# Two transformer layers with experts on one core: loads of the set-up, slots of the last expert, place of the last norm

### What does this kernel compute?

```python
x = _layernorm(x + windowed_attention(x))           # 16 heads of 16, window 64, rotary
x = _layernorm(x + channel_mix(x))                  # W_r, W_k, W_v, token shift
x = _layernorm(x + linear_attention(x))             # random features, 64 per head
x = _layernorm(x + block_forward(x))                # causal attention, then 8 experts

# block_forward, its end:
h2 = layernorm(x, ln2_g, ln2_b)
gates = softmax(flat @ Wgate)                       # top 2 of 8, capacity 1024 slots an expert
exp_in = zeros((E, capacity, d)).at[e_flat, p_eff].set(flat[t_flat], mode='drop')
hmid = gelu(einsum('ecd,edf->ecf', exp_in, W1) + b1[:, None, :], approximate=False)
exp_out = einsum('ecf,efd->ecd', hmid, W2) + b2[:, None, :]
moe = zeros((N, d)).at[t_flat].add(exp_out[e_flat, p_g] * gate[:, None])
return x + moe.reshape(Bb, Tt, d)
```

### What was edited?

The set-up awaits fewer loads, splits the first rows in two, and moves small loads to ScalarE's DMA queue; what is not needed at once is awaited later, in the long block. The last expert's slots are taken as a half and two quarters: hidden products, then values, of each in turn. The last norm moves into the experts' block; GpSimd computes its scales, ScalarE applies them to three tiles of four and VectorE to one.

```diff
 # set_up
         def _(sp):
-            sp.dma_start(u.src[:, :, :], ...).then_inc(loaded, 16)
-            for n in names:
-                sp.dma_start(made[n][:], a[n]).then_inc(loaded, 16)
+            sp.dma_start(u.id32[:, :], a["id32"]).then_inc(rows_in[0], 16)
+            for h in range(2):
+                sp.dma_start(u.src[:, 4 * h:4 * h + 4, :], x_rows[:, 4 * h:4 * h + 4, :]).then_inc(rows_in[h], 16)
+            sp.dma_start(u.rft[:, :].rearrange("p (j d) -> p j d", d=HD), a["rft"].unsqueeze(1).broadcast_to([64, P // HD, HD])
+                         ).then_inc(loaded, 16)
+            sp.dma_start(u.blocks[:, :], a["blocks"]).then_inc(loaded, 16)
             sp.dma_start(tables, a["tables"]).then_inc(loaded, 16)
-            for n in ("bk", "bv", "bo"):
-                sp.dma_start(made[n][:, :], ...).then_inc(loaded, 16)
-            for j in range(P // HD):
-                sp.dma_start(u.rft[:, HD * j:HD * j + HD], a["rft"]).then_inc(loaded, 16)
-            ...                      # slots, spare rows
+            for n in ("wqkv0", "cossin"):
+                sp.dma_start(made[n][:], a[n]).then_inc(first_weights, 16)
             sp.dma_start(u.y[:, :, :], ...).then_inc(early_in, 16)
-            sp.wait_ge(loaded, 16 * (count + 3))
             for n in LATER_WEIGHTS:
                 sp.dma_start(made[n][:], a[n]).then_inc(later, 16)
         def _(pe):
-            pe.wait_ge(loaded, 16 * (count + 3))
+            turn_tiles(pe, u.src, u, s, rows_in)
+            pe.wait_ge(loaded, 16 * count)          # count = 3
             pe.matmul(u.psum[:, 4, 0:P], u.rft[:, :], u.rft[:, :], start=True, stop=True).then_inc(gram, 1)
-            turn_tiles(pe, u.src, u, s)
         def _(act):
+            for n in LATER_SMALL:                   # 10 small ones
+                act.dma_start(made[n][:], a[n]).then_inc(later, 16)
+            for n in LATER_ROWS:                    # bk bv bo
+                act.dma_start(made[n][:, :], ...).then_inc(later, 16)
             take_turned(act, u.xa[:, :, 1:T + 1], u, s, 0)
+            act.dma_start(slots_dram..., a["empty"]).then_inc(later, 16)
+            for dram in (z_dram, x4_dram):
+                act.dma_start(dram[N:N + P, :], a["spare_rows"]).then_inc(later, 16)
 # the long block
+                    if t == 0 and not g:
+                        pe.wait_ge(first_weights, 32)
...
+                        if not b and not x[1]:
+                            dve.wait_ge(later, LATER_COUNT)
+                            dve.tensor_scalar(u.bk[:, :], u.bk[:, :], 1.0, None, ALU.add)
+                            chained(dve.tensor_scalar(u.bq_plus[:, :], u.bq[:, :], 1.0, None, ALU.add))
 # experts
+LAST_PARTS = ((0, BANK), (BANK, BANK + 2 * P), (BANK + 2 * P, CAP))
+def pieces_of(e):
+    return [(0, 1), (2, 3), (4, 5), (6, 7)] if e + 1 < E_ else [(0, 1), (2, 3), (4, 5), (6,), (7,)]
+def bank_of(e, t):
+    return t // 2 if e + 1 < E_ else 4 + t // 2 if t + 1 < CT else 0
+def hidden_order(e):
+    if e + 1 < E_:
+        return [(n, BANK * h, BANK * h + BANK) for n in range(NF) for h in range(2)]
+    return [(n, lo, hi) for lo, hi in LAST_PARTS for n in range(NF)]
...
+                parts = list(enumerate(hidden_order(e)))      # TensorE, the last expert
+                begun = 0
+                for part, whole in enumerate((pieces_of(e)[:2], pieces_of(e)[2:3], pieces_of(e)[3:])):
+                    ahead = min(NF * (part + 1) + 2, len(parts))
+                    for k, x in parts[begun:ahead]:
+                        hidden(e, k, *x)
+                    begun = ahead
+                    pe.wait_ge(s.h_done, 16 * e + NF * (part + 1))
+                    for tiles in whole:
+                        values(e, tiles)
...
 # the last norm, now in the experts' block
+            sp.wait_ge(s.summed, 16 * E_ * CT)
+            for h in range(HALVES):
+                sp.dma_start(u.rows[:, 4 * h:4 * h + 4, :], rows(x4_dram, h)).then_inc(rows_in[h], 16)
...
+                pool.wait_ge(last.root_ready, h + 1)          # GpSimd
+                link(pool.tensor_tensor(scales, root, root, ALU.mult))
+                link(pool.tensor_tensor(scales, scales, u.last_var[:, four], ALU.mult))
+                link(pool.tensor_scalar(scales, scales, -0.5, 1.5, ALU.mult, ALU.add))
+                link(pool.tensor_tensor(scales, scales, root, ALU.mult))
+                link(pool.tensor_tensor(u.shifts[:, four], u.last_mv[:, four, 0], scales, ALU.mult))
+                pool.tensor_scalar(u.shifts[:, four], u.shifts[:, four], -1.0, None, ALU.mult).then_inc(last.scale_ready, 1)
...
-                for t in range(2):                            # ScalarE
-                    i = 4 * h + t
+                for i in range(4 * h, 4 * h + 3):
                     ins = act.activation(u.rows[:, i, :], u.rows[:, i, :], ACT.Identity, scale=..., bias=...)
...
-                for i in range(4 * h + 2, 4 * h + 4):         # VectorE
-                    ins = dve.tensor_scalar(u.rows[:, i, :], ..., ALU.subtract, ALU.mult)
+                i = 4 * h + 3
+                dve.tensor_scalar(u.rows[:, i, :], ..., ALU.subtract, ALU.mult).then_inc(last.dve_ready, 1)
```

More of the change, by code:

```diff
@@ L586, with attend_and_pass_on @@
 SLOTS_OF = (((0, 1, 2), (3, 4), (5,)), ((0, 3, 5), (1, 4), (2,)))
-def attend_and_pass_on(nc, u, s, x_dram, later, early_in, slots_gathered, slots_dram, z_dram, x4_dram):
+LATER_SMALL = "iota next_token mur muk bq ln1g ln1b ln2g ln2b wgate".split()
+LATER_ROWS = "bk bv bo".split()
+LATER_WEIGHTS = "wout wr wk0 wv0 wq1 wk1 wv1 wo1 wproj wqkv1".split()
+LATER_COUNT = 16 * (len(LATER_WEIGHTS) + len(LATER_SMALL) + len(LATER_ROWS) + 3)
+def attend_and_pass_on(nc, u, s, x_dram, first_weights, later, early_in, slots_gathered, slots_dram, z_dram, x4_dram):
     plan = Plan(ORDER)
@@ L779, in _ @@
                         if b == 0 and x[1] == 0:
-                            pe.wait_ge(later, 16 * len(LATER_WEIGHTS))
+                            pe.wait_ge(later, LATER_COUNT)
                         ins = product(pe, out, xa, u.wout, x[1])
@@ L1257, in _ @@
                     dve.wait_ge(s.pj_ready, n + 1)
+                    if not n:
+                        dve.wait_ge(first_weights, 32)
                     if n >= 2:
@@ L1465, in attention_buffers, with turn_tiles @@
         u[name] = [u[f"{name}{i}"] for i in range(n)]
-def turn_tiles(pe, src, u, s, chunks=range(NC), half_ready=None):
+def turn_tiles(pe, src, u, s, rows_in):
     for h in range(2):
-        if half_ready is not None:
-            pe.wait_ge(half_ready, h + 1)
-        for c in chunks:
+        pe.wait_ge(rows_in[h], 16 if h else 32)
+        for c in range(NC):
             for t in range(4):
@@ L1528, in gather_tokens, with experts @@
             bounds_check=N + P - 1, oob_is_err=True).then_inc((s.x0_gathered, s.x1_gathered)[e % 2], 16)
-def experts(nc, u, s, slots_gathered, slots_dram, z_dram, w1_dram, b1_dram, w2_dram, b2_dram, x4_dram):
+LAST_SEMS = ("var_ready ln_done root_ready scale_ready act_ready dve_ready out_done chain dve_chain "
+             + " ".join(f"x{h}_in" for h in range(2 * B)))
+HALVES = 2 * B
+LAST_PARTS = ((0, BANK), (BANK, BANK + 2 * P), (BANK + 2 * P, CAP))
[7 more added lines that the diff above has]
+    return [(n, lo, hi) for lo, hi in LAST_PARTS for n in range(NF)]
+def experts(nc, u, s, last, slots_gathered, slots_dram, z_dram, w1_dram, b1_dram, w2_dram, b2_dram, x4_dram, out_dram):
     weights_in = (s.w0_in, s.w1_in)
     gathered = (s.x0_gathered, s.x1_gathered)
+    rows_in = [h for n, h in last._asdict().items() if n.startswith("x")]
     with nc.Block() as block:
@@ L1549, in _, with rows @@
                 load_expert(sp, e, u, s, w1_dram, w2_dram)
+            def rows(dram, h):
+                return dram[BANK * h:BANK * h + BANK, :].rearrange("(t p) d -> p t d", p=P)
+            sp.wait_ge(s.summed, 16 * E_ * CT)
+            for h in range(HALVES):
+                sp.dma_start(u.rows[:, 4 * h:4 * h + 4, :], rows(x4_dram, h)).then_inc(rows_in[h], 16)
+            for h in range(HALVES):
+                for applied in last.act_ready, last.dve_ready:
+                    sp.wait_ge(applied, h + 1)
+                sp.dma_start(rows(out_dram.rearrange("b t d -> (b t) d"), h), u.rows[:, 4 * h:4 * h + 4, :]
+                             ).then_inc(last.out_done, 16)
+            sp.wait_ge(last.out_done, 16 * HALVES)
         @block.gpsimd
@@ L1556, in _ @@
             gather_tokens(pool, 1, u, s, z_dram)
+            piece = 0
             for e in range(E_):
-                for q in range(4):
-                    pool.wait_ge(s.y_done, 4 * e + q + 1)
-                    for t in range(2):
-                        column = CT * e + 2 * q + t
+                for tiles in pieces_of(e):
+                    piece += 1
+                    pool.wait_ge(s.y_done, piece)
+                    for t in tiles:
+                        column = CT * e + t
```

(129 more changed lines are left out.)

8 lines of the change are left out of this document (2 added, 6 removed).

### What did one profiled run look like?

The page is one execution under the profiler, slowest core; times in us unless marked ns, Lnnn a source line. Parts: engine busy times, 40 slices in busy tenths (PEclk is TensorE's granted clock), DMA queues, the critical chain, the costliest instruction groups (busy, mean ns, idle before and its releaser), DMA issues. The chain is left out here.

```text
span 1913.8 us, 32830 instructions
## 1 busy us (share of the span) xinstructions
PE 1713.6 (90%) x10804; PEld 1106.0 (58%) x10804; DVE 1018.5 (53%) x2375; ACT 879.8 (46%) x1855; POOL 831.4 (43%) x1247
## 2 busy tenths in 40 slices
PE   4798998999999999999989999998279999999970
PEld 3565765665477666556756545545246776666750
DVE  3457676868566986847698677775101110001115
ACT  2355463657755364765536566765031222222202
POOL 4574564522377552248663243324434333234220
PEclk9899999999999899999999999999589999999995
DMA  5615235032344222254502223420313332333115
GB/s 190 92 19 67 35 79 68 14 55 68 53 74 100 24 34 35 68 68 69 112 2 40 52 50 41 68 67 22 121 59 85 83 69 49 70 85 88 23 17 181
DMA packets 93059, 124.17 MB, mean 65 GB/s; under 512 B 14065, under 2 KB 63153, under 8 KB 92737
## 3 DMA queue, kind: packets, MB, share of 16 engines
q1 hardware_dynamic: 78560, 105.24, 26.8%
q0 software_dynamic: 14336, 16.83, 5.3%
HBM read 45.70 MB, written 25.56 MB: 37 GB/s over the span
## 5 line engine op out<-in xcount | busy, mean ns | idle before, releaser
L1026 ACT ACTIVATE b_probs<-b_psum 128x512 f32<-128x512 f32 (+3 forms) x896 | 417.9, 544 | 179.3 <-PE b_psum L896 177.7
L1277 DVE TENSOR_REDUCE b_mneg<-b_psum 128x2 f32<-128x384 f32 (+5 forms) x608 | 333.5, 593 | 94.0 <-PE b_psum L883 92.4
L1372 POOL TENSOR_SCALAR_AFFINE_SELECT b_probs<-b_probs 128x512 f32<-128x512 f32 (+1 forms) x400 | 240.0, 611 | 314.8 <-ACT b_probs L1026 304.3
L883 PE MATMUL b_psum<-b_qk 96*128 96x192 bf16 (+4 forms) x1280 | 298.9, 300 | 6.0 <-DVE b_before L1249 2.7
L896 PE MATMUL b_psum<-b_qk 99*128 99x192 bf16 (+5 forms) x1344 | 262.8, 290 | 9.7 <-DMA b_qk<-b_mrow 6.4
L1656 DVE TENSOR_TENSOR b_ye<-b_psum,b_b2b 128x512 f32<-128x512 f32 x32 | 22.1, 692 | 428.9 <-PE b_psum L1611 428.9
L1635 ACT ACTIVATE b_hid<-b_psum,b_b 128x512 f32<-128x512 f32 x128 | 88.0, 687 | 317.9 <-PE b_psum L1602 317.9
L1564 POOL DMA_INDIRECT before_last_norm<-b_ye,b_ids x64 | 99.5, 1555 | 301.0 <-DMA before_last_norm<-b_ye,b_ids 156.2
L1611 PE MATMUL b_psum<-b_w,b_hid 128*128 128x256 f32 x1024 | 222.4, 379 | 0.8 <-ACT b_hid L1635 0.8
L1602 PE MATMUL b_psum<-b_xgt,b_w 128*128 128x512 f32 x512 | 221.7, 594 | 0.0
L1611 PEld LDWEIGHTS b_psum<-b_w,b_hid 128*128 128x128 f32 x1024 | 193.9, 190 | 27.6 <-ACT b_hid L1635 1.6
(11 more groups left out here) (212 smaller groups left out, 2431.6 us busy)
## 6 DMA issues: line engine op xcount, KB each, us to landing
b_qk<-b_split SPq DMA_DIRECT2D x372, 128.0 KB, 4.9
b_w<-in_W SPq DMA_DIRECT2D x16, 1024.0 KB, 7.8
b_src<-in_x SPq DMA_DIRECT2D x4, 1024.0 KB, 6.2
before_last_norm<-b_early SPq DMA_DIRECT2D x4, 1024.0 KB, 4.9
b_o<-before_last_norm SPq DMA_DIRECT2D x4, 1024.0 KB, 5.4
before_last_norm<-b_o SPq DMA_DIRECT2D x4, 1024.0 KB, 4.5
normed<-b_y SPq DMA_DIRECT2D x4, 1024.0 KB, 5.2
b_rows<-before_last_norm SPq DMA_DIRECT2D x8, 512.0 KB, 7.8
```

Source lines behind the costliest of these rows:

```text
L883: ins = pe.matmul(out[:, i, :], q[0:KS, h, P * t:P * t + P], q[0:KS, HG + h, a:e], start=not last, stop=True, skip_group_check=True)
L1026: act.activation(probs_of((g, h2, t), a, e)[:, heads[0]:heads[-1] + 1, :], bank, ACT.Exp, scale=SCALE).then_inc(s.exp_done, 1)
L1277: dve.tensor_reduce(out, in_bank(("max",) + x[1:], heads, e - a), AX.X, ALU.max, negate=True).then_inc(s.max_read, 1)
L1372: ins = pool.affine_select(out=block, in_=block, pattern=[[0, HG], [1 if ahead else -1, z - y]], compare_op=ALU.is_ge, fill=none, base=y - ...
```

### How fast was the old version?

| what | value |
|---|---|
| median of 3 runs | 1914.5 us (1913.64 to 1915.02) |
| profiled execution, its own time | 1915.56 us |
| its span in the trace | 1913.8 us |
| TensorE busy | 1713.6 us, 90% |
| VectorE busy | 1018.5 us, 53% |
| ScalarE busy | 879.8 us, 46% |
| GpSimd busy | 831.4 us, 43% |
| mean granted TensorE clock | 0.948 |
| 64 adding scatters, GpSimd's part of one | 1555 ns |

### What did the forecast say?

TensorE was taken to bound the long middle, with savings at the start, the scatters and the last norm: 1914.5 - 11 - 15.5 - 4 = 1884.0 us, range 1879 to 1893 us for later loads and a slow GpSimd chain.

### Did it help?

The kernel now needs 1.5% less time.

The changed kernel takes 1885.72 us (median of 4 runs, 1883.89 to 1886.80), the kernel before 1914.07 us beside it. The ratio is 0.9847, 95% interval 0.9832 to 0.9862: 28.4 us less. The profiled execution took 1886.32 us with a span of 1884.6 us. TensorE is busy for 1714.1 us as against 1713.6: no work went away, only time in which it had none.

The account below looks back on a forecast made before the run.

Parts of the forecast that it names:

- The scatter chain: Kernel's end: with half the last expert's slots ready early, only two scatters trail TensorE, norm loads follow without border; 15.5 us less.
- The norm: Last norm: less VectorE work per half, 3.44 us to 2.3, perhaps 2.4 or 2.7 through GpSimd; 27.5 us, 4 less.
- The start: Set-up: ScalarE's issues and copies end last, about 13.5 us, so the first projection starts near 14, 11 us earlier.
- TensorE passes that on in full: Long middle: TensorE bounds it, so the 11 us gained before the first projection carry through undiminished.
- The way to end slower: Experts: TensorE at half clock over one expert's 55.5 us of matmuls, adding 55.5 us, 1939.5 us; slower by over 0.2%: 0.02.

### Why was the prediction nearly right in sum, and wrong in several of its terms?

The main cause of the 28.4 us is at the end of the kernel: 21.5 us, by the traces, came from the time behind TensorE's last value, where TensorE had nothing to do. It shrank from 57.1 to 35.6 us (1913.8 - 1856.7, and 1884.6 - 1849.1). The split of the last expert gave about 10 us of it, the border that went away 4.4, and the shorter norm 6.8. The rest came from an earlier start, 5.1 us at the first work on rotated tiles (the rotary step behind the first projection), and 2.6 us more in the middle.

- **The scatter chain, forecast 15.5 us, measured 14.7.** The forecast said that eight adding scatters of 4.5 us, one behind the other, outlast the last expert's values, and that taking half of its slots first puts most of them under TensorE's work. That is what happened. With the last expert taken whole again the kernel took 1895.7 us, 10 more, and the wait from TensorE's last value to the norm's first load was 16.8 us and not 6.6 (before the change 21.3). The border between the blocks, which went away too, had cost the other 4.4 us. The split cost TensorE nothing: the last expert took 56.3 us before and 56.2 after.
- **The norm, forecast 4 us, measured 6.8: mis-sized.** The forecast was right that VectorE sets the pace at 3.44 us for every 512 rows, but put the new norm at 27.5 us from its first statistics, allowing for a slow GpSimd and for the DMA engines; it took 25.2, 6.3 less than the 31.5 before. The other 0.5 us lies between the first load and the first statistics, a stretch that the forecast left out. GpSimd's six small operations took 1.6 us for 512 rows, and the pitch became 2.25 to 2.31 us, which is what the forecast had for VectorE alone (about 2.3). With the scales back on VectorE and two tiles each, the pitch was 3.44 us and the kernel took 1891.4 us, 5.7 more.
- **The start, forecast 11 us, measured 5.1 at the first rotated tiles: this step failed.** The forecast took ScalarE's issues and copies, done by 13.5 us, for what ends last in the set-up, and had the first projection start near 14. They were done by 11.3. What ended last was SyncE, which issues ten later weight loads in the same block; the forecast did not count them. In the kernel before they had ended at 24.3 us, just ahead of ScalarE. With the loads already queued, one issue took 3.69 us instead of 0.43 and the last ended at 16.7, so the first projection began at 17.2 us, 3.2 later than forecast. With those ten issues moved to the next block it began at 12.8 us, and the kernel took 1881.4 us.
- **A term that the forecast did not have: the clock at the start, 2.7 us.** The first sixteen projection matmuls took 8.10 us instead of 5.40. Before the change TensorE had 0.9 us without work between the set-up's matmuls and the projection; in the changed kernel it is 7.4 us, the granted clock falls from 1.00 to 0.50 at 12.4 us, and it is back at 22.7, with seven of the sixteen left. In three other traces with this set-up they took 7.01 to 8.01 us, and in one of these the clock first rises inside the sixteen. With extra matmuls filling that time they took 5.40 us again. With the ten issues moved, the time without work was 2.6 us, and they still took 8.10: there the clock had not yet risen when the gap began. With the ten issues moved and the gap filled, the first rotated tiles came 11.8 us earlier than before the change: the 11 us were there, and of these two losses one took 4.1 and the other 2.7 us. That kernel took 1879.4 us.
- **"TensorE passes that on in full": it did, and 2.6 us more.** With the set-up alone changed the kernel took 1905.7 us, 9.0 less, with 6.1 us of it there at the first rotated tiles. In the changed kernel the extra comes in two places, from 5.2 us at 1100 to 6.4 at 1260, and to 7.5 where the experts run. In the first, the same matmuls took 1.2 us less: a stretch at a granted clock of 0.50, from 1103 to 1106 us before the change, is not there after it. Why the half-clock stretches fall differently was not tried, and stays open.
- **The way to end slower**, half the clock over a whole expert, did not occur: over the experts of the changed kernel, 1397.4 to 1849 us, the granted clock was 1.00. The forecast's reading that the trace before shows 0.50 only behind TensorE's work at the end is wrong, though. It shows it elsewhere too, as from 1357 to 1381 us ahead of the experts, where TensorE is idle (the clock is the third value from the end):

```profile
1357.00:1381.00 24.00, 0.00 (x0) 0.00 (x0) 0.00 (x0) 0.00 (x0) 15.55 (x16) 0.50 0.37 134
```

The forecast of 1884.0 us lies 1.7 us from the 1885.7 measured because its misses nearly cancel, which is luck: by the traces, 5.9 us too much at the start (3.2 for the late projection, 2.7 for the clock) and 0.8 in the scatter chain, against 2.8 too little in the norm and 2.6 in the middle. (The saving that it forecast, 30.5 us, compares with 29.2 between the two spans and 28.4 between the medians.)

### What carries over to other kernels?

Where a chain of dependent transfers outlasts the engine that feeds it, order that engine's last work so that most of the chain can start early: here that cost TensorE nothing and gave 10 us. When you ask what ends a block, count the issues of every engine in it, those nobody waits for too, and allow for an issue that takes longer once megabytes are queued before it: 3.6 to 4.3 us here instead of 0.43. A start that moves forward can leave TensorE a gap that was not there, and the first work behind it may then run at half the clock: here sixteen matmuls took 7.0 to 8.1 us instead of 5.4.

### What did the runs show of the hardware?

- An issue on SyncE's queue, 0.33 to 0.74 us each in the set-up of the kernel before, took 3.69 us in the changed kernel, with 3.9 MB issued ahead of it on that queue within 5 us and ten small loads on ScalarE's. In four more runs with the same set-up the same issue took 3.61 to 4.33 us. The ten issues took 0.33 to 0.87 us each when they came in the next block, from 12.2 us on. What in the queue such an issue waits for was not tried.
- Behind 4.5 us of set-up matmuls and 2.6 us without work, sixteen matmuls took 8.10 us; with the 2.6 us filled they took 5.40. These are the two levels, 1.2 and 2.4 GHz, with the change of level inside the sixteen of the first case. The Trainium skill, page "TensorE: Matmul & The Clock Gate", section "What's actually happening", states these two levels, the lower one for an idle or cold array and the higher for a busy one. The traces agree: 0.5 and 1.0 are the only values granted in them (other means are of stretches with both).
- GpSimd took 0.20 us for an operation on 128x4 floats and 0.28 us from one to the next through a semaphore; VectorE took 0.16 and 0.20. A short chain of such operations costs little more there.
- The border between two blocks cost 4.4 us more than a plain wait in the same block: with the last expert whole, from TensorE's last value to the norm's first load, 21.3 us with the border and 16.8 without it.
